# Constant products on TensorE ahead of the first attention, and the second attention's values projected in the load phase

### What is the reference?

```python
# first attention (2 heads of 64), keys from the context and from the tokens themselves
xn = layernorm(ctx, ln_x_g, ln_x_b)            # (16, 77, 96)
ln = layernorm(_layernorm(x), ln_l_g, ln_l_b)  # (16, 128, 128)
q  = ln @ Wq.T
kv = concat([xn @ Wkv.T, ln @ Wlkv.T], axis=1) # 77 + 128 = 205 keys
attn = softmax(where(mask, rmsnorm(q) * SCALE @ rmsnorm(k).T, -max))
x = x + (attn @ v) @ Wo.T + bo
x = x + expert_ffn(_layernorm(x))              # 16 experts
# second attention (16 heads of 8), keys and values from the raw context
kv1 = ctx @ Wkv1.T                             # k: first 128 columns, v: last 128
x = x + attention(_layernorm(x) @ Wq1.T, kv1)
x = x + quantized_ffn(x)
```

### What does the change do?

The values of the second attention leave the projections: they are made in the load phase by 16 products straight from the transposed context, four to a PSUM bank, and copied by ScalarE, a bank at a time. With them go GpSimd's copies, VectorE's copies of the values, and one of three projection products per batch. TensorE also issues 17 products of constants behind its last projection and 5 more at the start of the first attention; nobody reads their results. One wait of TensorE now names the copy of the context's keys and values in place of the removed one.

```diff
@@ -177,9 +177,16 @@
                 act.wait_ge(var_ready, k + 1)
                 nc.scalar.activation(deviation[:, 0:n], variance[:, 0:n], ACT.Sqrt).then_inc(dev_ready, 1)
 
+        def busy_array(out, n):
+
+            for _ in range(n):
+                nc.tensor.matmul(out[:, :], ones16, const16[:, 0:512], start=True, stop=True)
+
         keys1_loaded = sem("keys1_loaded")
         keys1_projected = sem("keys1_projected")
         keys1_ready = sem("keys1_ready")
+        values1_projected = sem("values1_projected")
+        values1_copied = sem("values1_copied")
         keys1_flat = keys1[:, :, :].rearrange("p b k -> p (b k)")
         context_t_flat = context_t[:, :, :].rearrange("p b k -> p (b k)")
 
@@ -218,6 +225,12 @@
                     nc.scalar.copy(keys1_flat[:, n * 512:min(n * 512 + 512, NB * CK)],
                                    bank[n][:, 0:min(512, NB * CK - n * 512)]).then_inc(keys1_ready, 1)
                 batched_rstd(0, None, act, 2 * NB)
+                act.wait_ge(memory_set, 4)
+                for g in range(4):
+                    act.wait_ge(values1_projected, g + 1)
+                    nc.scalar.copy(values1[:, 4 * g:4 * g + 4, :, 0:DH1].rearrange("p b h e -> p (b h) e"),
+                                   bank[3 + g][0:CK, :].rearrange("p (n e) -> p n e", e=DH1)
+                                   ).then_inc(values1_copied, 1)
 
             @block.tensor
             def _(pe):
@@ -227,6 +240,11 @@
                     nc.tensor.matmul(bank[n][:, 0:min(512, NB * CK - n * 512)], wkv1[:, 0:128],
                                      context_t_flat[:, n * 512:min(n * 512 + 512, NB * CK)], start=True, stop=True
                                      ).then_inc(keys1_projected, 1)
+                for g in range(4):
+                    for j in range(4):
+                        last = nc.tensor.matmul(bank[3 + g][0:CK, j * 128:(j + 1) * 128], context_t[:, 4 * g + j, :],
+                                                wkv1[:, 128:256], start=True, stop=True)
+                    last.then_inc(values1_projected, 1)
 
             @block.gpsimd
             def _(pool):
@@ -270,11 +288,9 @@
         a1_transposed = sem("a1_transposed")
         a1_lnT_ready = sem("a1_lnT_ready")
         a1_cnT_ready = sem("a1_cnT_ready")
-        a1_rawT_ready = sem("a1_rawT_ready")
         a1_projected = sem("a1_projected")
         a1_qkv_ready = sem("a1_qkv_ready")
         a1_ctx_kv_ready = sem("a1_ctx_kv_ready")
-        a1_values1_ready = sem("a1_values1_ready")
         a1_squares_ready = sem("a1_squares_ready")
         a1_ctx_squares_ready = sem("a1_ctx_squares_ready")
         a1_sums_ready = sem("a1_sums_ready")
@@ -285,7 +301,6 @@
         cn = [view(stage, 1024 * p + 128, CD)[0:CK] for p in range(2)]
         lnT = [view(stage, 1024 * p + 256, 128) for p in range(2)]
         cnT = [view(stage, 1024 * p + 384, CK)[0:CD] for p in range(2)]
-        rawT = [view(stage, 1024 * p + 464, CK)[0:CD] for p in range(2)]
         squares = [view(stage, 1024 * p + 544, 4, DH0) for p in range(2)]
         ctx_squares = [view(stage, 1024 * p + 800, 2, DH0)[0:CK] for p in range(2)]
 
@@ -296,11 +311,6 @@
                     if live(i, NB):
                         pool.wait_ge(a1_xn_ready, i + 1)
                         nc.gpsimd.tensor_tensor(x_all[:, i, :], x_all[:, i, :], bias_out[:, :], ALU.add)
-                    b = i - 1
-                    if live(b, NB):
-                        if live(b - 2, NB):
-                            pool.wait_ge(a1_projected, b - 1)
-                        nc.gpsimd.tensor_copy(rawT[(u + 1) % 2], context_t[:, b, :]).then_inc(a1_rawT_ready, 1)
                     b = i - 3
                     if live(b, NB):
                         if live(b - 2, NB):
@@ -331,8 +341,6 @@
                     if live(b, NB):
                         dve.wait_ge(a1_projected, b + 1)
                         nc.vector.tensor_copy(ctx_kv[:, b, :], bank[6 + u][0:CK, 0:256]).then_inc(a1_ctx_kv_ready, 1)
-                        nc.vector.tensor_copy(values1[:, b, :, 0:DH1], bank[6 + u][0:CK, 336:464].rearrange(
-                            "p (h e) -> p h e", h=H1)).then_inc(a1_values1_ready, 1)
                     b = i - 4
                     if live(b, NB):
                         dve.wait_ge(a1_squares_ready, b + 1)
@@ -397,15 +405,14 @@
                         pe.wait_ge(a1_lnT_ready, b + 1)
                         if live(b - 2, NB):
                             pe.wait_ge(a1_qkv_ready, b - 1)
-                            pe.wait_ge(a1_values1_ready, b - 1)
+                            pe.wait_ge(a1_ctx_kv_ready, b - 1)
                         nc.tensor.matmul(bank[4 + u][:, 0:384], lnT[u], w_token[:, :], start=True, stop=True)
                         pe.wait_ge(a1_cnT_ready, b + 1)
-                        nc.tensor.matmul(bank[6 + u][0:CK, 0:256], cnT[u], w_context[:, :], start=True, stop=True)
-                        pe.wait_ge(a1_rawT_ready, b + 1)
-                        nc.tensor.matmul(bank[6 + u][0:CK, 336:464], rawT[u], wkv1[:, 128:256], start=True, stop=True
+                        nc.tensor.matmul(bank[6 + u][0:CK, 0:256], cnT[u], w_context[:, :], start=True, stop=True
                                          ).then_inc(a1_projected, 1)
 
                 skewed(pe, NB, 4, step, unroll=2)
+                busy_array(bank[0], 17)
 
 
 
@@ -527,6 +534,7 @@
                                                        ident)
                         last.then_inc(a2_weights_transposed, 1)
 
+                busy_array(bank[7], 5)
                 skewed(pe, NB, 6, step, unroll=2)
 
             @block.scalar
```

### What did one profiled run look like?

One profiled execution on the slowest core, in us unless ns is written; L12 is line 12 of the kernel. 1 busy time (PEld: TensorE's weight loads), 2 busy tenths in 40 slices (PEclk: granted clock), 3 DMA queues, 4 the chain that ended last, 5 costly groups with the idle time before them and its releaser, 6 DMA issues. The chain is left out here.

```text
span 583.4 us, 9569 instructions
## 1 busy us (share of the span) xinstructions
PE 418.5 (72%) x2686; PEld 304.4 (52%) x2686; DVE 352.9 (60%) x1263; ACT 237.3 (41%) x489; POOL 159.3 (27%) x224
## 2 busy tenths in 40 slices
PE   2289599999966675399999999059888873950007
PEld 1165356566664453388888887035666663420007
DVE  1569323333337778755777752467877756689952
ACT  1267344444451000022222222045777774697322
POOL 1066322221000000125677776401212200013220
PEclk9589655555555979589999999557999997995559
DMA  9600000000002001124555542220000000000002
GB/s 240 247 0 1 0 2 0 0 0 1 1 0 81 0 0 51 33 74 139 146 147 147 147 94 30 26 69 1 3 0 0 0 1 2 0 1 0 0 0 73
DMA packets 21092, 25.61 MB, mean 44 GB/s; under 512 B 3500, under 2 KB 17773, under 8 KB 21069
## 3 DMA queue, kind: packets, MB, share of 16 engines
q1 hardware_dynamic: 12960, 19.19, 10.1%
q0 software_dynamic: 5632, 4.46, 5.3%
q10 hardware_dynamic: 2477, 1.67, 1.1%
HBM read 19.94 MB, written 5.37 MB: 43 GB/s over the span
## 5 line engine op out<-in xcount | busy, mean ns | idle before, releaser
L1021 POOL DMA_INDIRECT stage<-rows,gather_list x32 | 31.8, 993 | 121.0 <-issue 92.5
L1061 PE MATMUL bank<-stage,gate_all 128*128 128x256 f32 x256 | 60.4, 391 | 0.5 <-ACT stage L1112 0.5
L1031 POOL DMA_INDIRECT sums<-stage,scatter_list x32 | 51.0, 1594 | 17.4 <-issue 17.4
L1061 PEld LDWEIGHTS bank<-stage,gate_all 128*128 128x128 f32 x256 | 49.2, 197 | 7.3 <-ACT stage L1112 0.9
L1546 PE MATMUL bank<-wq,sig_all 128*128 128x128 f32 x96 | 12.4, 296 | 48.2 <-ACT sig_all L1597 48.2
L1126 DVE TENSOR_SCALAR onehot<-const,low 128x128 f16<-128x128 bf16 x256 | 44.4, 270 | 0.4 <-PEq L757 0.4
L1102 ACT ACTIVATE stage<-bank 128x512 f32<-128x512 f32 x32 | 19.1, 597 | 57.3 <-PE bank L1061 57.3
L1342 ACT COPY wT<-bank 77x512 f32<-77x512 f32 x64 | 32.9, 587 | 19.6 <-PE bank L1313 19.6
L1546 PEld LDWEIGHTS bank<-wq,sig_all 128*128 128x128 f32 x96 | 12.2, 212 | 49.0 <-ACT sig_all L1597 49.0
L1399 DVE TENSOR_REDUCE stage<-bank 128x4 f32<-128x308 f32 x64 | 28.7, 470 | 14.6 <-PE bank L1274 14.6
L1045 PE MATMUL bank<-gate_all,stage 128*128 128x128 f32 x256 | 35.6, 282 | 0.8 <-DVE stage L1120 0.6
(11 more groups left out here) (240 smaller groups left out, 980.0 us busy)
## 6 DMA issues: line engine op xcount, KB each, us to landing
gate_all<-in_expert_w SPq DMA_DIRECT2D x16, 768.0 KB, 5.4
rows<-rows_all SPq DMA_DIRECT2D x1, 1152.0 KB, 5.4
sums<-x_all SPq DMA_DIRECT2D x1, 1024.0 KB, 5.0
x_all<-sums SPq DMA_DIRECT2D x4, 256.0 KB, 3.4
out<-x_all SPq DMA_DIRECT2D x4, 256.0 KB, 2.3
stage<-rows,gather_list POOLq DMA_INDIRECT x32
sums<-stage,scatter_list POOLq DMA_INDIRECT x32
sig_all<-in_context ACTq DMA_DIRECT2D x1, 462.0 KB
```

Of the source, the lines that this page charges most:

```text
L1021: nc.gpsimd.indirect_dma_start(gathered[(u + 1) % 2][:, m, :], None, d["rows"], bass.IndirectOffsetOnAxis(gather_list[:, m:m + 1], 0)).the ...
L1031: nc.gpsimd.indirect_dma_start(d["sums"], bass.IndirectOffsetOnAxis(scatter_list[:, u, m:m + 1], 0), weighed[u][:, m, :], None, compute_op ...
L1061: last = nc.tensor.matmul(bank[1 + s + 2 * which][:, k * 256:(k + 1) * 256], w_slots[:, slot, which, c * 128:(c + 1) * 128], xT, start=Tru ...
```

### How fast was the old version?

| | |
|---|---|
| Time, median of 3 runs (lowest to highest) | 584.65 us (582.56 to 586.37) |
| Profiled execution, span from first to last instruction | 583.4 us |
| Its mean granted TensorE clock | 0.772 |
| Busy: TensorE, VectorE, ScalarE, GpSimd | 72%, 60%, 41%, 27% |
| Projections: first transpose to last product | 22.7 to 57.7 us |
| First attention: first transpose to last product | 63.0 to 161.0 us |
| Idle of TensorE between the two | 5.3 us |
| Load phase: last arithmetic of VectorE | 21.9 us |

### What was expected?

It took TensorE at its lower clock to bound the first attention: 584.65 - 31 (steps) - 1.5 (drain) - 6 (projections) + 1 (load phase) = 547; it predicted 549 us, 538 to 570 in 8 of 10 cases.

### Did it help?

New time over old: 0.9877, so faster.

The median is 575.9 us (574.83 to 577.31) against 584.17 us before (582.56 to 586.37), a ratio of 0.9877 with a 95% interval of 0.9846 to 0.9908. The forecast was 549 us. The profiled execution took 576.46 us, with a span of 574.6 us and a mean clock of 0.782.

What follows compares the result with a forecast made beforehand.

Steps and rivals of the forecast that it cites:

- 31 + 1.5: First attention: 15 steps at the upper clock save about 31 us, and the drain 1 to 2, summed as 1.5.
- the constants carry the clock over the gap: Between projections and first attention: constant products in TensorE's 5.3 us idle time keep its clock at 1.00, at no cost.
- so it lasts: First attention: a clock still at 1.00 on entry was expected to last, saving about 31 us over 15 steps.
- another stage: Evidence from elsewhere in the kernel: a clock once at 1.00 is held with TensorE busy 2.7 of 5 us.
- The step time at the upper clock: First attention: 2.0 us chain, 0.2 signal and 1.6 scores give 3.8 us per step, against 5.92 before.
- The projections and the load phase: Projections save 6 us, including a 4.2 us wait; ScalarE's four load-phase copies, some 2.4 us, delay the next block about 1.
- GpSimd's late start: Projections: GpSimd still starts only at 29.4 us and its squares are needed, so the saving was counted as 6 us.
- The strongest way to the other side: Clock falls at attention's first waits, GpSimd keeps projections' length, lower-clock constants delay the block's end: about 588 us; no separate chance.

### Why was the prediction wrong?

**Main cause.** The change gained 8.3 us where about 35 were forecast, and most of that in the projections: the attention begins 4.8 us earlier (58.17 instead of 63.00 us), chiefly because TensorE no longer waits 4.2 us for GpSimd's first copy of the context. That wait taken away alone, with all other work of the kernel before in place, gave 578.0 us against 583.75. The constants, meant for the attention, brought nothing that could be measured: the values moved without them took 576.6 us against 575.9 with them. The attention itself became 1.4 us shorter, where the prediction had 31 + 1.5.

**The step that failed** was the one from "the constants carry the clock over the gap" to "so it lasts". The first half holds: the clock was 1.00 when the attention began. But at about 61.2 us, 3.0 us into the attention, it fell to 0.50 and stayed there for the remaining 93 us at 5.93 us per step. The fall came as TensorE began to wait for ScalarE with the second batch's scores (from 61.15 us, 1.53 us long), so that wait can hardly have caused it; ahead of it lay idle times of 0.42 and 0.56 us and the products of a pipeline that is not full yet. The prediction took as its measure another stage, where the clock was 1.00 with TensorE busy 2.7 of 5 us. That row was too short: the trace of the kernel before goes on as follows (first the five microseconds behind the row used, then one more; busy us and count of each engine, TensorE first, and the granted clock third from the end).

```profile
200.00:205.00 5.00, 2.72 (x18) 2.03 (x16) 4.17 (x22) 0.60 (x1) 0.00 (x0) 1.00 0.00 0
205.00:206.00 1.00, 1.00 (x3) 0.82 (x4) 0.72 (x4) 0.00 (x0) 0.00 (x0) 0.58 0.00 0
```

The clock that the prediction called held fell to 0.50 there too, at about 205.2 us. And in the 3 us ahead of the fall in the attention TensorE was busy 2.4 us (0.65 + 0.79 + 1.00), a larger share, and lost the clock. A busy share read in one stage was no measure of what holds the clock in another.

With six more constant products in each of the attention's first four steps the clock stayed at 1.00 to the attention's end and the kernel took 541.5 us in one run; with them in all 16 steps it also stayed, in four runs with a median of 551.1 us; with them in the first step alone it fell later, at about 65.5 us, and the kernel took 575.0 us. So what was missing lies in the pipeline's first steps, not in the gap between the blocks. Which part of them loses the clock stays open: the added products both fill a wait (1.53 us became 0.60) and make the step's work denser, and no run separates the two. The Trainium skill, "TensorE: Matmul & The Clock Gate", section "A second HAM failure mode: psum-queue depth-cycling", tells of a bf16 kernel whose clock goes back and forth between its two levels because TensorE idles briefly and often between groups of products. The trace agrees in part: short idle times, of 0.42 and 0.56 us, lay ahead of the fall, but here the clock fell once and did not come back within the stage.

**The step time at the upper clock was right.** The prediction worked out 3.8 us from the scores and the chain through maximum, exponential and copy; with the attention's first four steps filled, the steps behind them took 3.62 us at the upper clock, and the wait that ended last was for ScalarE's copy, as forecast. In that execution the attention took 64.2 us instead of the 98.0 of the kernel before, 33.7 us less; the prediction had 31 + 1.5.

**The projections and the load phase came out about as forecast, in part by luck.** The prediction took 6 us off for the projections and added 1 us for the load phase, 5 in all; the profiled execution gave 5.0 from the first transpose to the attention's first (35.3 instead of 40.3 us) and lost 0.2, 4.8 in all. GpSimd's late start (29.48 us) was named, but not sized: its squares now hold TensorE for 1.8 us at 31 us, and the clock fell to 0.50 from 34 to 37 us behind that wait. That fall is not in every execution: in those of the kernels with the first four steps, or the first alone, filled, which are the same up to there, the clock stayed at 1.00 and the attention began at 56.6 and 56.5 us. The steady pace changed little: GpSimd's squares come every 1.71 us before (39.84 to 53.53 us, eight batches) and every 1.60 us after (40.81 to 50.40 us, six batches). The load phase cost so little because the four copies took 2.0 us, but ended only 0.5 us behind VectorE's last work.

**The strongest way to the other side** had the clock fall at the attention's first waits, and it did fall in the attention's first step. It did not make the kernel slower, because the constants behind the projections ran at the upper clock (17 in 3.8 us) inside idle time, and because the projections did become shorter.

**Open.** 6.2 us of the gain are there when TensorE ends the attention. The other 2 us or so lie in later blocks that the change does not touch: 419.8 us from there to the end, 422.4 before. Single executions differ by as much there: with the values moved and no constants it was 422.5 us, with the wait alone taken away 419.4, with the first four steps filled 418.7. So no cause in the change is shown for these 2 us. Whether the filled first steps would hold the clock without the 22 constants ahead of them was not tried.

### What carries over to other kernels?

In this kernel constant products that kept TensorE's clock over a gap were lost on a stage whose first steps did not hold it: read the first steps of a pipeline, not its steady state, and fill those too until the clock is seen to hold. Once the steady state was reached, more of them only cost: in all 16 steps they took 4.34 us per step, in the first four alone the rest ran at 3.62 us. When another stage serves as the measure of what holds the clock, read it until the clock falls. And before a gain is put down to less work, look for the single wait that the moved work had caused.

### What was unexpected of the hardware?

A stage can run at either clock and stay there: the same attention loop ran 93 us at 0.50, in its middle with TensorE shown busy all the time (10.00 of 10 us), and, entered at 1.00 with its first steps filled, kept 1.00 to its end with TensorE busy 18.1 to 18.6 of 20 us. Being shown busy throughout did not bring the upper clock back in this stage, though in the projections of the same execution it came back: TensorE was busy 2.00 of 2 us from 24 to 26 and from 26 to 28 us, and the clock rose from 0.50 to 1.00 at about 27.1 us. How the attention was entered decided 34 us here (575.9 against 541.5 us, the latter one run).
